# A quantised product moved inside the attention stage ahead of it

### What does this kernel compute?

```python
# layer 3, the attention: S = 512 queries, 1024 keys, 256 wide
attn = softmax(q @ k.T * scale) @ v
# the last layer
x = x + L3_ffn(layernorm(x), rhs)

def L3_ffn(lhs, rhs):
    lhs_scale = maximum(max(abs(lhs), axis=2, keepdims=True), 1e-12) / 127
    rhs_scale = maximum(max(abs(rhs), axis=0, keepdims=True), 1e-12) / 127
    q_lhs = clip(round(lhs / lhs_scale), -127, 127).astype(int8)
    q_rhs = clip(round(rhs / rhs_scale), -127, 127).astype(int8)
    acc = q_lhs @ q_rhs
    return acc * lhs_scale * rhs_scale
```

### Which lines change?

The separate stage of the last layer goes, and its work is issued from inside the attention stage, in four pairs of blocks in the order in which the attention finishes them (pair i holds the chunks i and i + 4). The moments of a pair follow the statistics of its second block. Pairs 0, 1 and 2 are normalised and rounded by VectorE after the reciprocals of blocks 3, 5 and 7; each pair has a square root of its own on ScalarE, after the exponentials of blocks 4, 6 and 7 and, for pair 3, at the end. TensorE turns pairs 0 and 1 ahead of the weighting of the last block, and multiplies behind it. The turned blocks and the products use the banks that hold the scores. Each pair is stored as soon as it is added to x. Layer 2's attention shares the function and has no output to store, so its path is unchanged. The old function, whose lines are in the listing of the kernel before, is deleted.

```diff
--- before.py
+++ after.py
@@ -1857,7 +1857,107 @@
                         norm.low(dve, (n - 5) // 2)
-def attend_phase(nc, g, d, tag, phi, share):
+def int8_layer(nc, ctx, g, banks, out_dram):
+    def sb(name, shape, dt=F32):
+        return ctx.enter_context(nc.sbuf_tensor(f"{name}_i8", shape, dt))
+    xn, scaled = sb("xn", [P, TC, D]), sb("scaled", [P, TC, D])
+    mv, rstd = sb("mv", [P, TC, 2]), sb("rstd", [P, TC])
+    step, inverse = sb("step", [P, TC]), sb("inverse", [P, TC])
+    qT = sb("qT", [P, TC // 2, KC, 2 * P], BF16)
+    turned = [banks[:, 0, i * 512:(i + 1) * 512].rearrange("p (k q) -> p k q", k=KC) for i in range(2)]
+    acc = [banks[:, 1, i * 512:(i + 1) * 512].rearrange("p (j e) -> p j e", j=2) for i in range(2)]
+    stats_done, moments_done, deviation_done = g.sem("i8_stats_done"), g.sem("i8_moments_done"), g.sem("i8_deviation_done")
+    normal_done, own_steps, rounded_done = g.sem("i8_normal_done"), g.sem("i8_steps"), g.sem("rounded_done")
+    turned_done, qT_done, acc_done = g.sem("i8_turned_done"), g.sem("qT_done"), g.sem("i8_acc_done")
+    x_done, stored = g.sem("x_done"), g.sem("stored")
+    own = None
+    def chunk(u):
+        return u % 2 * 4 + u // 2
+    def pair(ap, i):
+        return ap.rearrange("p (b i) e -> p b i e", b=2)[:, :, i, :]
+    def start(dve):
+        nonlocal own
+        own = Chain(dve, own_steps)
+    def moments(dve, i, last_stats):
+        last_stats.then_inc(stats_done, 1)
+        dve.wait_ge(stats_done, i + 1)
+        for u in (2 * i, 2 * i + 1):
+            dve.bn_aggr(mv[:, u, :], g.stats[:, chunk(u), :]).then_inc(moments_done, 1)
+    def root(act, i):
+        act.wait_ge(moments_done, 2 * i + 2)
+        act.activation(rstd[:, 2 * i:2 * i + 2], mv[:, 2 * i:2 * i + 2, 1], ACT.Sqrt, bias=g.eps[:, 0:1]).then_inc(deviation_done, 1)
+    def quantise(dve, i):
+        mine = slice(2 * i, 2 * i + 2)
+        part = xn[:, mine, :]
+        dve.wait_ge(moments_done, 2 * i + 2)
+        dve.wait_ge(deviation_done, i + 1)
+        own.link(dve.reciprocal(rstd[:, mine], rstd[:, mine]))
+        for u in (2 * i, 2 * i + 1):
+            dve.tensor_scalar(xn[:, u, :], g.x[:, chunk(u), :], mv[:, u, 0:1], rstd[:, u:u + 1],
+                              ALU.subtract, ALU.mult).then_inc(normal_done, 1)
+        dve.wait_ge(normal_done, 2 * i + 2)
+        own.link(dve.tensor_reduce(step[:, mine], part, X, ALU.max, apply_absolute_value=True))
+        own.link(dve.tensor_scalar(step[:, mine], step[:, mine], 1e-12, 1.0 / INT8_MAX, ALU.max, ALU.mult))
+        own.link(dve.reciprocal(inverse[:, mine], step[:, mine]))
+        for u in (2 * i, 2 * i + 1):
+            own.step(dve.tensor_scalar(xn[:, u, :], xn[:, u, :], inverse[:, u:u + 1], INT8_MAX, ALU.mult, ALU.min))
+        own.wait()
+        dve.tensor_scalar(part, part, -INT8_MAX, ROUND, ALU.max, ALU.add).then_inc(rounded_done, 1)
+    def turn(pe, i):
+        pe.wait_ge(rounded_done, i + 1)
+        if i >= 2:
+            pe.wait_ge(qT_done, i - 1)
+        for j in range(2):
+            for k in range(KC):
+                last = pe.transpose(turned[i % 2][:, k, j * P:(j + 1) * P], xn[:, 2 * i + j, k * P:(k + 1) * P], g.ident[:, :])
+        last.then_inc(turned_done, 1)
+    def take_turned(act, i):
+        act.wait_ge(turned_done, i + 1)
+        act.activation(qT[:, i, :, :], turned[i % 2], ACT.Copy, bias=-ROUND).then_inc(qT_done, 1)
+    def multiply(pe, i):
+        pe.wait_ge(qT_done, i + 1)
+        if i >= 2:
+            pe.wait_ge(x_done, i - 1)
+        for j in range(2):
+            for k in range(KC):
+                last = pe.matmul(acc[i % 2][:, j, :], qT[:, i, k, j * P:(j + 1) * P], g.rhs_q[:, k, :],
+                                 start=j == 0 and k == 0, stop=k == KC - 1, skip_group_check=True)
+        last.then_inc(acc_done, 1)
+    def add(dve, i):
+        dve.wait_ge(acc_done, i + 1)
+        for j in range(2):
+            u = 2 * i + j
+            own.step(dve.scalar_tensor_tensor(scaled[:, u, :], acc[i % 2][:, j, :], step[:, u:u + 1], g.rhs_scale[:, :], ALU.mult, ALU.mult))
+        own.wait()
+        dve.tensor_tensor(pair(g.x[:, :, :], i), pair(g.x[:, :, :], i), scaled[:, 2 * i:2 * i + 2, :], ALU.add).then_inc(x_done, 1)
+    def store_pair(sp, i):
+        sp.wait_ge(x_done, i + 1)
+        sp.dma_start(pair(out_dram, i), pair(g.x[:, :, :], i)).then_inc(stored, 16)
+    def wait_stored(sp):
+        sp.wait_ge(stored, 16 * (TC // 2))
+    q = Shared()
+    q.start, q.moments, q.root, q.quantise, q.turn, q.take_turned = start, moments, root, quantise, turn, take_turned
+    q.multiply, q.add, q.store_pair, q.wait_stored = multiply, add, store_pair, wait_stored
+    return q
+def attend_phase(nc, g, d, tag, phi, share, out_dram=None):
@@ -1889,6 +1989,7 @@
         turned_done, pT_hi_done, pT_lo_done, out_done = sem("turned_p_done"), sem("pT_hi_done"), sem("pT_lo_done"), sem("attn_out_done")
         phi_loaded, phi_read = [sem("phi_loaded0"), sem("phi_loaded1")], sem("phi_read")
         dve_steps, inverted, added = sem("attend_steps"), sem("inverted"), sem("added")
+        int8 = int8_layer(nc, ctx, g, scores, out_dram) if out_dram is not None else None
         with nc.Block() as block:
             @block.sync
@@ -1900,6 +2001,10 @@
                         for b in range(B):
                             sp.wait_ge(phi_read, 2 * i + b + 1)
                             sp.dma_start(phi_sb[b][:, :], phi[b * 4 + i + 1]).then_inc(phi_loaded[b], 16)
+                if int8 is not None:
+                    for i in range(TC // 2):
+                        int8.store_pair(sp, i)
+                    int8.wait_stored(sp)
             @block.tensor
             def _(pe):
@@ -1943,6 +2048,15 @@
                     if n + 1 < NU:
                         turn(n + 1)
                     weigh_values(n)
+                    if int8 is not None and n == NU - 2:
+                        int8.turn(pe, 0)
+                        int8.turn(pe, 1)
+                if int8 is not None:
+                    int8.multiply(pe, 0)
+                    int8.multiply(pe, 1)
+                    for i in (2, 3):
+                        int8.turn(pe, i)
+                        int8.multiply(pe, i)
             @block.scalar
             def _(act):
@@ -1965,10 +2079,20 @@
                 exponentials(0, 0)
                 for n in range(NU):
                     period(n, n % B, n + 1 < NU)
+                    if int8 is not None and n in (3, 5, 6):
+                        int8.root(act, n // 2 - 1 if n < 6 else 2)
+                if int8 is not None:
+                    int8.take_turned(act, 0)
+                    int8.take_turned(act, 1)
+                    int8.root(act, 3)
+                    int8.take_turned(act, 2)
+                    int8.take_turned(act, 3)
             @block.vector
             def _(dve):
                 own = Chain(dve, dve_steps)
+                if int8 is not None:
+                    int8.start(dve)
                 def add_phi(n, b, uses):
                     dve.wait_ge(scores_done, n + 1)
@@ -2004,7 +2128,9 @@
                     dve.wait_ge(out_done, n + 1)
                     dve.scalar_tensor_tensor(g.x[:, c, :], out[:, n % 2, 0:D], inverse[n % B][:, :], g.x[:, c, :], ALU.mult, ALU.add).then_inc(added, 1)
                     dve.wait_ge(added, n + 1)
-                    take_stats(dve, g, (c,))
+                    last = take_stats(dve, g, (c,))
+                    if int8 is not None and n % 2 == 1:
+                        int8.moments(dve, n // 2, last)
                 if phi is not None:
                     own.link(dve.tensor_tensor(g.x[:, :, :], g.x[:, :, :], row(g, "bv2").rearrange("p (o e) -> p o e", o=1).to_broadcast([P, TC, D]), ALU.add))
@@ -2018,7 +2144,14 @@
                     if n > 0:
                         add_output(n - 1)
                     invert(n)
+                    if int8 is not None and n in (3, 5, 7):
+                        int8.quantise(dve, (n - 3) // 2)
                 add_output(NU - 1)
+                if int8 is not None:
+                    int8.add(dve, 0)
+                    int8.quantise(dve, 3)
+                    for i in range(1, TC // 2):
+                        int8.add(dve, i)
 NB2 = T * TOP2 // P + E2 - 1
@@ -2910,84 +3043,6 @@
                     add_output(n)
-def int8_phase(nc, g, d, out_dram):
...
 def four_layers(nc, d, out_dram, upto=99):
     g = Shared()
     with ExitStack() as ctx:
@@ -3088,11 +3143,7 @@
             with ExitStack() as turned:
                 allocate_turned(nc, turned, g, "n6")
                 l3_front_phase(nc, g, d)
-            attend_phase(nc, g, d, "a3", None, g.share0)
-        if upto < 7:
-            return store(nc, g, out_dram)
-
-        int8_phase(nc, g, d, out_dram)
+            attend_phase(nc, g, d, "a3", None, g.share0, out_dram)
 def store(nc, g, out_dram):
```

### Where does the old version spend its time?

How to read it: one execution, slowest core, us unless ns; L and a number is a source line. 1 busy time by engine, 2 the same in 40 slices (tenths; PEclk the granted TensorE clock), 3 DMA queues, 4 the chain that set the end, 5 groups by cost and what they waited for, 6 DMA issues and landing times. The chain is left out here.

```text
span 1482.9 us, 24620 instructions
## 1 busy us (share of the span) xinstructions
PE 1386.1 (93%) x8330; PEld 1108.5 (75%) x8330; DVE 891.9 (60%) x1708; ACT 687.0 (46%) x1118; POOL 379.0 (26%) x388
## 2 busy tenths in 40 slices
PE   5899999699999999999999989999998988899795
PEld 4544444478888888888888868788887877788685
DVE  6788887645555555555555674344446757655656
ACT  5266667244334443344334345556554354454432
POOL 2102223312211222122211235333330025644100
PEclk9799999879999999999999988999999989999897
DMA  7801120021121111111110001455553233433000
GB/s 244 251 25 45 47 74 11 22 99 43 43 63 42 42 42 59 47 42 42 46 60 28 15 26 41 118 143 146 135 140 101 96 103 96 144 100 111 29 1 29
DMA packets 66105, 110.95 MB, mean 75 GB/s; under 512 B 12635, under 2 KB 41821, under 8 KB 65149
## 3 DMA queue, kind: packets, MB, share of 16 engines
q1 hardware_dynamic: 64173, 105.03, 24.3%
q0 software_dynamic: 1872, 5.13, 1.0%
HBM read 91.00 MB, written 19.07 MB: 74 GB/s over the span
## 5 line engine op out<-in xcount | busy, mean ns | idle before, releaser
L1269 DVE TENSOR_TENSOR hidden_l<-silu_l,up_l 128x512 f32<-128x512 f32 x128 | 88.0, 688 | 220.9 <-ACT silu_l L1207 220.9
L1207 ACT ACTIVATE silu_l<-gate_l 128x512 f32<-128x512 f32 x128 | 76.6, 598 | 309.7 <-PE up_l L76 309.7
L834 DVE TENSOR_REDUCE maxima<-a_scores 128x1 f32<-128x512 f32 x256 | 163.9, 682 | 35.1 <-PE a_scores L787 33.3
L812 ACT ACTIVATE probs<-b_scores 128x1024 f32<-128x1024 f32 x128 | 131.1, 1024 | 71.0 <-PE b_scores L748 69.7
L1240 POOL TENSOR_TENSOR gu_lo_l<-gu_raw_l,gu_hi_l 128x1024 fp32r<-128x1024 f32 x31 | 74.4, 2399 | 299.0 <-ACT gu_hi_l L1199 299.0
L76 PE MATMUL out_l<-dn_hi_l,h_lo_l 128*128 128x256 f32 x512 | 144.9, 283 | 0.0
L75 PE MATMUL out_l<-dn_lo_l,h_hi_l 128*128 128x256 f32 x512 | 144.9, 283 | 0.0
L74 PE MATMUL out_l<-dn_hi_l,h_hi_l 128*128 128x256 f32 x512 | 144.7, 283 | 0.0
L1293 DVE SCALAR_TENSOR_TENSOR x_sb<-out_l,cw,x_sb 128x256 f32<-128x256 f32 x256 | 109.0, 478 | 22.4 <-PE out_l L76 18.1
L1275 DVE TENSOR_TENSOR h_lo_l<-hidden_l,h_hi_l 128x512 fp32r<-128x512 f32 x128 | 102.1, 798 | 3.2
L74 PE MATMUL gate_l<-xnT_hi_n,gu_hi_l 128*128 128x512 f32 x256 | 101.5, 396 | 1.7 <-DVE xnT_lo_n L191 1.7
(11 more groups left out here) (531 smaller groups left out, 3542.8 us busy)
## 6 DMA issues: line engine op xcount, KB each, us to landing
gu_raw_l<-w_units SPq DMA_DIRECT2D x32, 512.0 KB, 3.8
spread_l<-cw_rows SPq DMA_DIRECT2D x64, 256.0 KB, 3.8
dn_raw_l<-w_units SPq DMA_DIRECT2D x32, 256.0 KB, 2.6
k_stack<-k_stacks SPq DMA_DIRECT2D x8, 768.0 KB, 5.8
staged_l<-w_experts SPq DMA_DIRECT2D x24, 256.0 KB, 2.9
up_raw_l<-w SPq DMA_DIRECT2D x40, 128.5 KB, 3.4
dn_raw_l<-w SPq DMA_DIRECT2D x40, 128.0 KB, 2.0
phi_a<-fside SPq DMA_DIRECT2D x8, 512.0 KB, 3.2
```

What stands on the lines that cost most here:

```text
L812: act.activation(probs[u % 4][:, :, :], b_scores[:, u % 2, :, :], ACT.Exp, scale=SCALE).then_inc(exp_done, 1)
L834: dve.tensor_reduce(maxima[k // 16][:, i // 2, i % 2:i % 2 + 1], a_scores[:, (AU * r + k) % A_BANKS, :], X, ALU.max).then_inc(a_read, 1)
L1207: act.activation(silu[:, q % 2, :], gate[:, q % 2, :], ACT.Silu).then_inc(silu_done, 1)
L1269: dve.tensor_tensor(hidden[:, q % 2, :], silu[:, q % 2, :], up[:, q % 2, :], ALU.mult).then_inc(hidden_done, 1)
```

### What were the times without the change?

| | before |
|---|---|
| device time, median of 3 runs | 1483.7 us (1481.92 to 1487.88) |
| the profiled execution's own time | 1484.65 us |
| its span in the profile | 1482.9 us |
| mean granted clock of TensorE | 0.962 |
| busy: TensorE, VectorE, ScalarE | 1386.1, 891.9, 687.0 us |

### What did the forecast say?

TensorE was taken to bound the attention and VectorE the quantised product behind it. Moving pairs 0 and 1 into the attention, less a 1.1 us stall, shrinks the span by 6.6 us to 1477.2 us, between 1474.0 and 1480.5.

### Faster or slower?

New time over old: 0.9942, so faster.

The changed kernel took 1474.54 us (median of 7 runs, 1470.54 to 1477.65) against 1482.14 us for the kernel before (7 runs, 1479.15 to 1488.0): a ratio of 0.9942, with a 95% interval of 0.9926 to 0.9959, so 0.58% faster. The ratio comes from all the runs, not from the two medians, which alone give 0.9949. Measured again, the same two kernels gave 0.9956 (0.9943 to 0.9970), 0.44% faster.

A forecast was written before the change was run, and what follows sets the result against it.

The forecast's parts named there:

- The sum for the end: VectorE's serial chain behind the attention: with pairs 0 and 1 moved into the attention, the span shrinks by 6.6 us.
- The odds: Whole program: faster by over 0.5% at 0.37, within 0.5% at 0.59, slower by over 0.5% at 0.04.
- The stall: Last block of the attention: early pair 1 delays the maximum, so TensorE's last turn comes 1.1 us later.
- The way to a slower end: Attention: early pairs (3.0 us each) and square-root table switches stretch two TensorE periods in full, 12 us, for 1488.0.

### Why was the prediction right in its sum and missed in its odds?

The main cause of the outcome: VectorE does the quantisation of two of the four pairs of blocks (3.1 us each) while TensorE is still busy with the attention, and a third one mostly under the last weighting (1457.65 to 1460.74 us, where the weighting's last product starts at 1459.74), instead of in a chain behind it. The chain from the last block's addition to x to the end of the last addition falls from 19.56 to 10.33 us; the last block's addition itself comes 2.5 us later, behind the third pair. From the second turn (transpose) of probabilities in this attention to the end of the span the kernel before takes 65.16 us and the changed one 58.48. With the same pairs, one shared stage and the same stores, but all quantisations with their square roots and turns behind the last block, it is 65.27 us, and the program is as fast as before (ratio 0.9998, 0.9985 to 1.0010).

**The sum for the end held.** The prediction said that the end would shrink by 6.6 us: block 7's addition with its moments, one rescaling, one quantisation and three rescalings would be all that is left behind the third pair, with a store of about 2.8 us. Measured: 6.7 us, with the store's part 2.83 us. A quantisation was put at 3.0 us and takes 3.09. The prediction's own positions give 6.7 us (1482.9 - 1476.2), which it wrote as 6.6, and 1483.7 - 6.6 is 1477.1, not 1477.2; both slips are 0.1 us.

**The odds missed.** The step that failed is the one from the end to the whole program. The prediction put the difference in the stages ahead of the change at nothing, and so gave its 0.4% as most likely a change within 0.5% (0.59, against 0.37 for a faster kernel). The first measurement gave 0.58% (interval 0.41 to 0.74%). The end brought no more than was forecast: 6.7 us of 1482.14 is 0.45%, and the second measurement of the same two kernels gave 0.44% (0.30 to 0.57%). The rest of the first figure is about 2 us, and in the first pair of traces the second turn started 2.3 us earlier (1415.42 instead of 1417.74 us). Stages that no edit touched differ by as much: the same turn started at 1417.74 and 1413.76 us in two traces of the kernel before, at 1415.42 and 1411.22 in two of the changed one. So, as far as these runs show, it was chance on which side of 0.5% a gain of 0.45% was measured: above it the first time, below it the second.

This wander goes with TensorE's busy time. Busy times ahead of the second turn in the two traces of the kernel before (stretch, length, busy us and number of instructions of PE, its weight loads, VectorE, ScalarE and GpSimd, granted clock of TensorE, DMA share, GB/s):

```profile
0.00:1417.74 1417.74, 1336.98 (x7991) 1063.91 (x7992) 849.87 (x1614) 669.66 (x1095) 378.97 (x388) 0.97 0.26 77
...
0.00:1413.76 1413.76, 1332.64 (x7991) 1060.62 (x7992) 849.77 (x1614) 669.51 (x1095) 379.18 (x388) 0.97 0.26 78
```

For the same 7991 matmuls TensorE is busy 4.3 us less, VectorE and ScalarE 0.1 to 0.2. The mean granted clock of the two whole executions is 0.962 and 0.964; why it differs stays open. A lasting gain of these stages isn't shown. The kernel with all quantisations behind the last block runs the same instructions ahead of the second turn as the changed one. From its ratio of 0.9998 and its stage, 0.1 to 0.2 us longer, these stages would be some 0.5 us shorter than in the kernel before, an estimate; the interval of the ratio allows anything from 2.4 us shorter to 1.4 longer.

The predicted 1477.2 us also started from 1483.7, the median of three runs, where seven gave 1482.14. The time measured, 1474.54, lies in the range of 1474.0 to 1480.5, near its lower edge; 1.6 of the 2.7 us between forecast and measurement are this start.

**The stall was right in size and half right in cause.** The prediction charged 1.1 us of TensorE's time to the second early pair, as it delays the maximum that the last exponential waits for. The last turn came 0.98 us late. But the exponential started as a load of its table ended, 0.15 us after the last step of the maximum. With that pair put off and its square root left early, the last turn was still 0.98 us late; with the square roots taken out and the pair left early it was 0.86 late; with both put off it was on time (35.97 us after the second turn, 35.98 before). The prediction looked at ScalarE's loads only as a way to a slower end and put them at nothing in the likely sum; with that pair put off they alone cost 0.98 us. Beside the early pair they cost hardly anything on top (0.98 against 0.86) because they run beside VectorE's pair, not behind it.

**The way to a slower end did not come.** It had two periods of TensorE stretched in full, 12 us. For the first early pair the opposite shows in the two timelines, of the kernel before:

```profile
1437.37 1.22 DVE L1986 TENSOR_REDUCE neg_max_a<-scores_a 128x1 f32<-128x1024 f32 x1 [1.54 <-PE scores_a L76]
...
1443.55 1.04 PE L1923 MATMUL turned_p_a<-ident_sb,probs_a 128*128 128x128 f32 x8
```

and of the changed kernel:

```profile
1436.66 1.22 DVE L2110 TENSOR_REDUCE neg_max_a<-scores_a 128x1 f32<-128x1024 f32 x1
...
1441.25 1.04 PE L2028 MATMUL turned_p_a<-ident_sb,probs_a 128*128 128x128 f32 x8
```

From the second turn, the maximum of block 5 moves from 19.63 to 21.24 us, 1.6 later, yet the turn that needs it stays (25.81 before, 25.83 after): scores of the next block stand ahead of it in TensorE's order. The last block has no scores ahead of its turn, so there the same delay shows.

**What the pieces and the boundary did.** They cancel, which the prediction didn't set out. In the kernel with all pairs behind the last block, quantising by pairs costs VectorE 12.3 us where halves cost 10.0, and the removed boundary saves 1.96 - 0.20 us ahead of the first reciprocal and 0.46 us of waiting for products. The pieces cost more because part of an instruction's time doesn't shrink with its length: the largest magnitude over 1024 elements takes 1.22 us and over 512 elements 0.69, so by estimate 0.53 us for each 512 and about 0.16 us fixed; the two short steps behind it take 0.17 to 0.18 us for two blocks as for four. The Trainium skill (VectorE: DVE Perf Modes, the section on the TRN2 errata) states a fixed extra cost per instruction as well, and for an addition of two fp32 operands a measured 691 ns at 512 elements; the trace agrees, with 0.69 us for the 128x512 addition.

### What carries over to other kernels?

Work of a serial end is worth moving into a stage that another engine bounds when the engine that does it idles there, even where the pieces don't fit the idle time: what counts is whether the bounding engine has work of its own queued ahead of what is delayed (block 5: 1.6 us of delay, none passed on; the last block: 1.0 us passed on). Look on every engine for what holds the delayed instruction, because two causes side by side can cost as much as one, and removing one of them alone brought 0.1 us or nothing here. Where the expected gain is near the size of the program's own wander, measure the touched stage from a mark in the trace (here to 0.1 us) and give the odds for the whole program from the sum and the spread of its runs: 4 us ahead of the mark is more than half of the 6.7 us gained.

### What did the hardware show that was not expected?

- A load of a table on ScalarE takes 1.28 us and runs ahead of the wait of the activation that needs it. In the changed kernel the load for block 5's exponential began at 1436.91 us, right behind a copy that ended at 1436.89, while VectorE's maximum, which that exponential waits for, ran from 1436.66 to 1438.06. With the second early pair put off and only the load in the way, the last exponential came 1.44 us later than in the kernel before (35.70 instead of 34.26 us after the second turn): the load, and about 0.15 us because the copy ahead of it ended before the load began, where without a load the exponential starts 0.92 us after the start of a copy of 1.03 us. The Trainium skill (ScalarE: Activation LUTs, What ACT_TABLE_LOAD costs) puts a switch at about 1283 ns of load plus about 1380 ns of drain; the trace agrees on the load (1.28 us), not on the drain, as at most 0.02 us lie on either side of these loads, and the measurement decides.
- Two traces of the same kernel place the start of its last stages 4.0 and 4.2 us apart, while those stages themselves repeat within 0.12 us. TensorE's busy time ahead of them differs by 4.3 and 4.7 us. Of ten runs of the kernel with all pairs behind the last block, the fastest took 1477.97 us at a mean granted clock of 0.966 and the slowest 1484.2 at 0.960.
